# Row sums on VectorE alone with two split transfers per chunk, and four store buffers in the projections

### What is the reference?

```python
# layer 0: the adjacency with its row sums
A_prime = a * A;  A_prime[diag] += 1 - a
out = relu((A_prime / A_prime.sum(axis=1)[:, None]) @ x @ W.T + b)
# layer 1
out = relu(adj @ (x @ kernel) + bias)
# layer 2: normalized diffusion and a masked softmax of cosine similarities
# layer 3: attention with 4 heads
q, k, v, x_r = x @ Wq + bq, x @ Wk + bk, x @ Wv + bv, x @ Ws + bs
...
```

### What does the change do?

In layer 0, quads 3 and 7 of every chunk but the first are now split as in layer 1 (`SPLIT0`); for them ScalarE and VectorE also make the rounded and the low part of x (`x0_hi`, `x0_lo`) in the first chunk. GpSimd no longer adds partial row sums: VectorE adds both halves of each folded pair to `part` itself. The query and skip stores of the projections have four buffers each instead of two.

```diff
-SPLIT0 = ()
+SPLIT0 = (3, 7)
+SAVES = 4
...
-        pairs = [sb(f"pairs{b}", [P, CW], F32, only0) for b in range(2)]
...
-        skip_out = [sb(f"skip_out{b}", [P, CW], F32, prep) for b in range(2)]
-        q_out = [sb(f"q_out{b}", [P, 2, CW], F32R, prep) for b in range(2)]
+        skip_out = [sb(f"skip_out{b}", [P, CW], F32, prep) for b in range(SAVES)]
+        q_out = [sb(f"q_out{b}", [P, 2, CW], F32R, prep) for b in range(SAVES)]
...
-        splits = [quad(0, j, q) for j in range(NC) for q in SPLIT0]
+        splits = [quad(0, j, q) for j in range(1, NC) for q in SPLIT0]
...
-        TREE = 3
+        TREE = 15
+        TREE_AT = (0, 3, 7, 11)
...
# PE, linear
-                    pe.wait_ge(part_added, (GROUPS - 1) * (j + 1))
+                    pe.wait_ge(tree_done, TREE * (j + 1))
...
# ACT, chunk j of layer 0
                 for q in range(NQD):
                     split_high(0, j, q)
+                    if j == 0:
+                        m = slice(CW * q, CW * q + CW)
+                        act.wait_ge(x_loaded[q], 16)
+                        act.copy(x0_hi[:, m], xa[:, m]).then_inc(x0_hi_done, 1)
...
# POOL
-            def add_sums(j, groups):
-                for g in groups:
-                    pool.wait_ge(tree_done, TREE * (GROUPS * j + g + 1))
-                    if g > 1:
-                        pool.wait_ge(part_added, (GROUPS - 1) * j + g - 1)
-                    pool.tensor_tensor(part[j % 2][:, :], part[j % 2][:, :], pairs[(3 * j + g) % 2][:, :], ALU.add)\
-                        .then_inc(part_added, 1)
...
# DVE, row_sums
+                t0, t1 = tree[:, :, 0, :], tree[:, :, 1, :]
+                p = part[j % 2][:, :].rearrange("p (h n) -> p h n", h=2)
                 if k == 0:
                     wait(dve, lin_mm[0], j - 1)
-                    dst = part[j % 2]
+                    dve.tensor_tensor(p, t0, t1, ALU.add).then_inc(tree_done, 1)
                 else:
-                    wait(dve, part_added, 3 * j + k - 2)
-                    dst = pairs[(3 * j + k) % 2]
-                dve.tensor_tensor(dst[:, :].rearrange("p (h n) -> p h n", h=2),
-                                  tree[:, :, 0, :], tree[:, :, 1, :], ALU.add).then_inc(tree_done, 1)
+                    dve.tensor_tensor(p, p, t0, ALU.add).then_inc(tree_done, 1)
+                    dve.wait_ge(tree_done, n + 3)
+                    dve.tensor_tensor(p, p, t1, ALU.add).then_inc(tree_done, 1)
...
# DVE, chunk j of layer 0, after row_sums(j, k)
+                    if j == 0:
+                        for q in (2 * k, 2 * k + 1):
+                            m = slice(CW * q, CW * q + CW)
+                            dve.wait_ge(x0_hi_done, q + 1)
+                            dve.tensor_tensor(x0_lo[:, m], xa[:, m], x0_hi[:, m].bitcast(F32), ALU.subtract)\
+                                .then_inc(x0_lo_done, 1)
                     for q in (2 * k, 2 * k + 1):
                         split_low(0, j, q)
...
# projections: ACT and DVE
-                wait(act, q_saved[c], 8 * (j - c))
+                wait(act, q_saved[j % SAVES], 16 * (j // SAVES))
...
-                wait(dve, skip_saved[b], 8 * (j - b))
-                plus(j, 8, turned[2], bias_s, skip_out[b][:, :])
+                wait(dve, skip_saved[j % SAVES], 16 * (j // SAVES))
+                plus(j, 8, turned[2], bias_s, skip_out[j % SAVES][:, :])
```

More of the change, by code:

```diff
@@ L269, in graph_layers @@
         x1_lo_done = sem("x1_lo_done")
-        part_added = sem("part_added")
         agg_out = [sem(f"agg_out{l}") for l in range(2)]
@@ L315, in graph_layers @@
         x3c_in = [sem(f"x3c_in{j}") for j in range(NC)]
-        q_saved = [sem(f"q_saved{b}") for b in range(2)]
-        skip_saved = [sem(f"skip_saved{b}") for b in range(2)]
+        q_saved = [sem(f"q_saved{b}") for b in range(SAVES)]
+        skip_saved = [sem(f"skip_saved{b}") for b in range(SAVES)]
         q_in = [sem(f"q_in{h}") for h in range(HEADS)]
@@ L419, in quad @@
             return NQD * (NC * l + j) + q
-        splits = [quad(0, j, q) for j in range(NC) for q in SPLIT0]
+        splits = [quad(0, j, q) for j in range(1, NC) for q in SPLIT0]
+        N_SPLIT0 = len(splits)
         splits += [quad(1, j, q) for j in range(NC) for q in range(NQD)]
         split_no = {g: k for k, g in enumerate(splits)}
-        N_SPLIT0 = NC * len(SPLIT0)
-        TREE = 3
+        TREE = 15
+        TREE_AT = (0, 3, 7, 11)
         def slot(g):
@@ L435, in ring_before @@
         def ring_before(k):
-            depth = HI0 if k < N_SPLIT0 + HI0 else HI
+            if N_SPLIT0 <= k < N_SPLIT0 + HI0:
+                return splits[max(n for n in range(N_SPLIT0) if ring(n) == ring(k))]
+            depth = HI0 if k < N_SPLIT0 else HI
             if N_SPLIT0 + HI0 <= k < N_SPLIT0 + HI:
@@ L452, in projections_over @@
             eng.wait_ge(pp_mm, PPM * NC)
-            for b in range(2):
-                eng.wait_ge(q_saved[b], 16 * NC // 2)
-                eng.wait_ge(skip_saved[b], 16 * NC // 2)
+            for b in range(SAVES):
+                eng.wait_ge(q_saved[b], 16 * NC // SAVES)
+                eng.wait_ge(skip_saved[b], 16 * NC // SAVES)
         def one(ap):
@@ L475, in load_quad @@
                     if g - RAW < NQD * NC:
-                        sp.wait_ge(tree_done, TREE * ((g - RAW) // 2) + 1)
+                        sp.wait_ge(tree_done, TREE * ((g - RAW) // NQD) + TREE_AT[(g - RAW) % NQD // 2] + 1)
                 src = a_cols[2 * j:2 * j + 2, :, q * QT:(q + 1) * QT, :].rearrange("h p m n -> p h m n")
@@ L576, in _ @@
             for j in range(NC):
-                b = j % 2
+                b = j % SAVES
                 sp.wait_ge(pp_dve, PPD * j + 3)
@@ L645, in aggregate @@
                         pe.wait_ge(x1_lo_done, q + 1)
-                    if l == 0 and j == 0:
-                        pe.wait_ge(x0_lo_done, q * GROUPS // NQD + 1)
+                    if l == 0 and j == 1:
+                        pe.wait_ge(x0_lo_done, NQD)
                     h = high[ring(split_no[g])]
@@ L982, in split_high @@
                     if l == 1 and j == 0 and q >= HI0:
-                        act.wait_ge(tree_done, TREE * GROUPS * NC)
-                        act.wait_ge(part_added, (GROUPS - 1) * NC)
+                        act.wait_ge(tree_done, TREE * NC)
                     act.copy(high[ring(k)][:, :, :, :], raw[:, slot(g), :, :, :]).then_inc(high_done, 1)
@@ L1120, in project @@
                 act.activation(k_out[c][:, 0, :], turned[1][:, :], ACT.Identity, bias=bk[:, :]).then_inc(pp_act, 1)
-                wait(act, q_saved[c], 8 * (j - c))
+                wait(act, q_saved[j % SAVES], 16 * (j // SAVES))
                 act.wait_ge(pp_mm, PPM * j + 3)
-                act.activation(q_out[c][:, 0, :], turned[0][:, :], ACT.Identity, bias=bq[:, :]).then_inc(pp_act, 1)
+                act.activation(q_out[j % SAVES][:, 0, :], turned[0][:, :], ACT.Identity, bias=bq[:, :]).then_inc(pp_act, 1)
                 if j + 1 < NC:
@@ L1240, in row_norm @@
                 pool.tensor_tensor(ssq[:, 2, :], ssq[:, 0, :], half[:, 0:1].to_broadcast([P, CT]), ALU.pow).then_inc(rn_pool, 1)
[L1242 to L1248, removed]
+            for j in range(NC):
+                norm_root(0, j)
             pool.wait_ge(lin_chain[0], CHAIN01[0] * NC)
@@ L1400, in row_sums @@
             def row_sums(j, k):
-                n = TREE * (GROUPS * j + k)
+                n = TREE * j + TREE_AT[k]
                 g = quad(0, j, 2 * k)
@@ L1644, in _ @@
                     finish2(HC - 1)
-                low_part(j, 2, turned[0], bq, q_out[b])
+                low_part(j, 2, turned[0], bq, q_out[j % SAVES])
                 for h in range(3, HEADS):
```

### What does the profiler show before the change?

How to read it: one execution, slowest core, us unless ns; L and a number is a source line. 1 busy time by engine, 2 the same in 40 slices (tenths; PEclk the granted TensorE clock), 3 DMA queues, 4 the chain that set the end, 5 groups by cost and what they waited for, 6 DMA issues and landing times.

```text
span 1971.1 us, 39747 instructions
## 1 busy us (share of the span) xinstructions
PE 1933.0 (98%) x14592; PEld 1501.5 (76%) x14592; DVE 1661.9 (84%) x3390; ACT 1520.3 (77%) x2073; POOL 1076.4 (55%) x707
## 2 busy tenths in 40 slices
PE   8999999999999999999899999999999999999998
PEld 3444478877999999998577877777777777787776
DVE  4999899999888888888678888888888888888886
ACT  0000167757878878876599999999999999999997
POOL 1322253344888888888655646455555555555420
PEclk9999999999999999999899999999999999999999
DMA  9988899969888888885623323223232232322300
GB/s 355 332 293 305 287 337 364 354 249 323 286 289 287 288 291 283 291 282 185 237 77 99 92 77 93 79 85 100 66 98 78 81 100 71 100 71 81 101 14 7
DMA packets 121869, 368.94 MB, mean 187 GB/s; under 512 B 10992, under 2 KB 36336, under 8 KB 121680
## 3 DMA queue, kind: packets, MB, share of 16 engines
q1 hardware_dynamic: 120816, 364.37, 54.9%
q0 software_dynamic: 720, 1.97, 0.3%
q10 hardware_dynamic: 144, 0.07, 0.0%
HBM read 355.88 MB, written 10.49 MB: 186 GB/s over the span
## 4 chain that ended last, share of the span: by engine, by line
PE 82%; DVE 9%; POOL 2%; DMA 2%; ACT 2%; issue 2%; SPq 1%; DVEq 0%; ACTq 0%; POOLq 0%
PE turned L887 22%; PE pair L870 13%; PE sums L904 12%; PE pair L666 9%; PE turned L738 5%; DVE low L1426 5%; PE pair L628 3%; PE pair L630 3%; PE pair L629 3%; PE turned L755 1%; PE turned L754 1%; PE turned L763 1%; PE sums L755 1%; PE sums L754 1%; PE sums L763 1%
## 5 line engine op out<-in xcount | busy, mean ns | idle before, releaser
L887 PE MATMUL turned<-ident,score 128*128 128x128 f32 x4096 | 524.0, 274 | 0.7 <-ACT probt L1149 0.7
L1140 ACT ACTIVATE score<-score,negmax 128x2048 f32<-128x2048 f32 x256 | 514.3, 2016 | 7.1 <-DVE negmax L1684 7.1
L887 PEld LDWEIGHTS turned<-ident,score 128*128 128x128 f32 x4096 | 472.3, 141 | 56.3 <-issue 1.7
L1149 ACT COPY probt<-turned 128x512 f32<-128x512 f32 x832 | 431.0, 601 | 28.4 <-PE turned L887 28.4
L1266 POOL TENSOR_TENSOR mix_lo<-mix,mix_hi 128x512 fp32r<-128x512 f32 x248 | 317.4, 1307 | 82.1 <-ACT mix_hi L1067 82.1
L870 PE MATMUL pair<-keys,qs 128*128 128x512 f32 x1024 | 340.6, 434 | 3.7 <-ACT keys L1128 2.5
L1671 DVE CUSTOM_DVE_ANT_0 score<-pair,mask 128x1024 f32<-128x1024 f32 x256 | 305.1, 1220 | 34.0 <-PE pair L870 32.6
L1671 DVE CUSTOM_DVE_ANT_0 score<-pair,xb 128x1024 f32<-128x1024 f32 x256 | 305.1, 1220 | 32.5 <-PE pair L870 32.3
L1312 POOL TENSOR_SCALAR mask<-rows 128x1024 bf16<-128x1024 f32 x64 | 232.4, 3631 | 86.9 <-DMA rows<-in_adj_rows 83.8
L1558 DVE SCALAR_TENSOR_TENSOR mix<-cols,dis,turned 128x256 f32<-128x256 f32 x512 | 220.0, 475 | 62.4 <-PE sums L763 31.7
L1312 POOL TENSOR_SCALAR xb<-rows 128x1024 bf16<-128x1024 f32 x64 | 232.4, 3631 | 66.6 <-DMA rows<-in_adj_rows 63.6
(11 more groups left out here) (159 smaller groups left out, 3309.5 us busy)
## 6 DMA issues: line engine op xcount, KB each, us to landing
rows<-in_adj_rows SPq DMA_DIRECT2D x256, 512.0 KB, 5.1
raw<-in_adj_cols SPq DMA_DIRECT2D x127, 1024.0 KB, 5.2
cols<-in_adj_cols SPq DMA_DIRECT2D x128, 512.0 KB, 4.5
qs<-q_dram SPq DMA_DIRECT2D x128, 64.0 KB
q_dram<-q_out SPq DMA_DIRECT2D x8, 512.0 KB, 7.4
rest_in<-rest_dram SPq DMA_DIRECT2D x16, 256.0 KB, 6.5
xa<-in_x SPq DMA_DIRECT2D x8, 256.0 KB, 10.3
keep_xt<-in_x_t SPq DMA_DIRECT2D x8, 256.0 KB, 4.8
```

What stands on the lines that cost most here:

```text
L887: mm = pe.transpose(turned[slot][:, m * P:(m + 1) * P], score[s % 2][:, t * P:(t + 1) * P], ident[:, :])
L1140: act.activation(score[s % 2][:, m], score[s % 2][:, m], ACT.Exp, bias=negmax3[:, s % 2:s % 2 + 1], accum_out=den3[:, h, half_, i:i + 1]). ...
L1149: act.copy(probt[:, 4 * q:4 * q + 4, i * P:(i + 1) * P], turned[bank_no[STEPS * jj + s, q] % 3][:, :].rearrange("p (m n) -> p m n", m=4))\
```

### What were the times without the change?

| what | value |
|---|---|
| median of 3 runs | 1977.62 us (1977.56 to 1978.13) |
| the profiled execution | 1972.9 us |
| its span | 1971.1 us |
| TensorE busy | 1933.0 us, 98% |
| VectorE busy | 1661.9 us, 84% |
| ScalarE busy | 1520.3 us, 77% |
| GpSimd busy | 1076.4 us, 55% |
| float32 matmuls of layer 0 (L666) in the chain that ended last | 9.5% of the span |
| VectorE, first low part of layer 1 starts | 244.02 us |

### Faster or slower?

The kernel now needs 0.94% more time.

The changed kernel took 1997.41 us (median of 4 runs, 1996.36 to 1997.75) against 1977.71 us before in the same comparison; the ratio is 1.0094, 95% interval 1.0082 to 1.0105. The change costs 19.7 us, almost 1%.

A forecast was written before the change was run, and what follows sets the result against it. VectorE was to replace TensorE as layer 0's bound, at 30.9 us per chunk against 29.25 us. 1977.6 + 23 (layer 0's delay) - 4 (projections) = 1997 us, range 1986 to 2004 us.

The forecast's parts named there:

- VectorE's load per chunk: Layer 0: 24.3 us without GpSimd's additions, plus 4.4 us of low parts and 2.2 us of additions, 30.9 us.
- The base of 24.3 us: Layer 0: VectorE's chunk summed from its timeline, with GpSimd's additions out of the way, before low parts and added additions.
- TensorE's own pace with two split transfers: Layer 0: split transfers of 2.57 us against 3.45 us save 1.8 us per chunk; TensorE alone would need 27.5 us.
- The start: Layer 0, chunk 0: three sums of 4.9 us, eight low parts of 0.6 us, 1 to 2 us waiting: 50 us.
- The delay at layer 1's first low part: After chunk 0, seven chunks of 30.9 us end at 266 to 267 us, against 244.0 us before: 23 us later.
- GpSimd's additions stretch VectorE's operations: Layer 0: GpSimd's additions stretch a few VectorE operations, up to 1.9 us for the normalization.
- Layer 1 is unchanged and keeps that delay.: Layer 1: it adds nothing and passes on layer 0's delay of 23 us.
- The projections: Projections: four buffers remove store waits in the last four chunks, about 5 us, some 4 us of it reaching the end.
- The strongest way to the other side: Layer 0: VectorE runs shorter or overlaps more, TensorE paces at 27.5 us; saves 12 plus 4 us, 1962 us; faster: 0.06.

The follow-up runs named there:

- the row sums alone: Kernel before with only the row-sum additions moved from GpSimd to VectorE, no split transfers, two store buffers: 1976.68 us, ratio 0.9991.

### Why was the prediction right?

The main cause of the loss: splitting two transfers per chunk gave VectorE more work than it gave TensorE relief, and with that VectorE became the engine that sets the pace of layer 0. A chunk went from 29.25 us (TensorE's) to 30.52 us (VectorE's), and TensorE lost 12 us more by the middle of the second chunk, where it first had to wait for VectorE. With 2.2 us of VectorE's additions per chunk left out of the changed kernel, and nothing else changed, the chunk took 28.35 us and the whole kernel 18.6 us less, 1978.84 us; that shows it.

- **VectorE's load per chunk, forecast 30.9 us from a sum of durations.** Measured 30.52 us. The base of 24.3 us was 0.4 us too large: without the extra additions the chunk was 28.35 us, and less the two low parts (4.4 us) that leaves 23.95 us. The additions cost 30.52 - 28.35 = 2.17 us, as forecast (2.2 us). What mattered was that the sum was made for the engine that was not the bottleneck. In the kernel with the additions moved and no splits VectorE waited 2.81 us per chunk for TensorE; that is the room it had, and the two low parts need 4.4 us. The Trainium skill, "VectorE: DVE Perf Modes", section "The perf-mode tier table (the rule you actually need)", gives 2293 ns for a float32 `tensor_tensor` of 2048 elements and puts that form at 1×, its slowest tier. The trace agrees with the figure: 2.28 us for the low part.
- **TensorE's own pace with two split transfers, forecast 27.5 us per chunk.** Missed by 0.4 us: with VectorE's load lowered TensorE ran its chunks in 27.87 us. The forecast took 0.214 us per matmul from 131 matmuls in 28 us of layer 1, but 12 of those are short ones of 128 columns. A split transfer takes 2.72 us, not 2.57 us, and two of them save 1.4 us per chunk, not 1.8 us. The forecast total didn't depend on this term, as VectorE was the bound; the forecast of the other outcome, 1962 us, did.
- **The start, forecast to end chunk 0 on VectorE at 50 us.** The next chunk began at 50.38 us. The forecast didn't say how this reaches TensorE: chunk 1's first split transfer found its low part missing for 9.78 us, and the linear part behind it began at 64.35 us instead of 52.43 us. VectorE had begun that chunk at 50.28 us before, so it was no later now, but TensorE hadn't needed its output there. So 12 of the 21 us arise by the middle of the second chunk. From there to the last linear part within layer 0, six chunks on, the lag grew from 11.9 us to 18.7 us (246.64 against 227.95 us), by 0.4 us in the first of them and 1.27 us in each of the others. The remaining 2.6 us lie in the last half chunk and the step into layer 1. In the forecast this was one sum along VectorE, so it came out near the total without telling these apart.
- **The delay at layer 1's first low part, forecast 23 us.** Measured 21.3 us. VectorE's chunks were 0.4 us shorter than forecast, 50.38 + 7 x 30.52 = 264.0 us, and the step into layer 1 took 1.3 us more, to 265.31 us.
- **GpSimd's additions stretch VectorE's operations.** Right, and two runs give the price: with the splits but the additions still on GpSimd a chunk was 31.38 us; with the same VectorE instructions per chunk and GpSimd's additions gone it was 28.35 us. The difference of 3.03 us is the normalization (3.04 against 1.11 us) and one row-sum addition (3.38 against 2.28 us). To free VectorE of this for 2.17 us of own additions is worth 0.86 us per chunk once VectorE is the bound, and nothing while TensorE is: with the additions moved but no splits the kernel took 1976.68 us, within the error of the kernel before. The Trainium skill, "SBUF — State Buffer", section "SBUF: two separate sides", says that VectorE and GpSimd share one pair of ports: whichever of a GpSimd operation and a VectorE operation with two inputs in SBUF starts first holds it for its whole instruction, while the other is blocked. The trace agrees: with the splits and GpSimd's additions, such an addition, 1368 ns on the mean before, took 3.27 us beside VectorE's low part.
- **"Layer 1 is unchanged and keeps that delay."** This missed in the traces: layer 1 added 6.3 us (27.6 against 21.3 us). 2.1 us of it arose in its first chunk, where VectorE waited 2.77 us for TensorE's row sums instead of 0.67 us. The granted clock was 0.83 from 264 to 284 us, and before 0.91 from 244 to 264 us. With one VectorE addition less the clock was 1.00 from 250 to 270 us and this wait 0.63 us. That the clock is the cause is likely, but no run changed it alone. The other 4.1 us or so go with a single long GpSimd operation that also appears with the store buffers alone, so they aren't the change's. The profiled execution of before lacked it, which would make the spans differ by more than the medians.
- **The projections, forecast 4 us.** Measured 3.1 us with the four store buffers alone (interval about 0.4 to 4 us), and 3.4 us between the traces (27.66 to 24.24 us later). The waits between the chunks went as forecast; the landing of the last stores, which layer 3 waits for, takes part of it back.
- **The strongest way to the other side, a faster kernel with TensorE at 27.5 us per chunk.** It didn't come: TensorE had 1.4 us less to do per chunk, but waited about 1.0 us for each steady low part.

The parts also add up in the timed medians: the splits alone cost 28.5 us, the stores give 3.1 us, and moving the additions beside the splits gives 7 x 0.86 = 6.0 us (6.5 us between the two traces at layer 1's first low part): 28.5 - 3.1 - 6.0 = 19.4 us, against 19.7 us measured. The agreement is closer than the parts are known. The mechanism was right; of the terms, layer 0 was 1.7 us too large, the 2.1 us of layer 1's first chunk were left out, and the gain in the projections was 0.9 us too large. With the measured terms the sum is 21.3 + 2.1 - 3.1 = 20.3 us. So the closeness of the total (1997 and 1997.41 us) owes something to errors that offset each other, and is partly luck.

### What carries over to other kernels?

When work is taken from the engine that sets the pace, add up what the change puts on the engine next to it, chunk by chunk, before looking at the gain: here 1.4 us of relief for TensorE came with 4.4 us on a VectorE that was 94% busy in layer 0. Look at the start of the stage by itself: an engine that begins late is harmless until another must wait for its output, and the first such hand-over pays the whole lag. Moving a helper's additions to a busy engine can pay when the two stretch each other, but only once that engine is the bound.

### What did the runs show of the hardware?

The first of layer 1's eight GpSimd power operations on `ssq` (128x4 values) took about 11.97 us in four of the six profiled executions looked at (the kernel after, the stores alone, the splits alone, one addition less) and 1.03 us in the other two (before, the row sums alone). The next six took 3.16 us and the last 1.17 us in the kernels before and after. GpSimd's operation in the kernel before, then GpSimd's, ScalarE's and VectorE's timelines of the kernel after at that point:

```profile
291.05 1.03 POOL L1240 TENSOR_TENSOR ssq<-ssq,half 128x4 f32<-128x4 f32 x1
```

```profile
314.49 11.97 POOL L1237 TENSOR_TENSOR ssq<-ssq,half 128x4 f32<-128x4 f32 x1
341.15 3.16 POOL L1237 TENSOR_TENSOR ssq<-ssq,half 128x4 f32<-128x4 f32 x1
```

```profile
326.55 1.28 ACT L1002 ACTIVATE xn<-xa,ssq 128x128 f32<-128x128 f32 x4 [6.10 <-POOL ssq L1237]
```

```profile
329.66 2.29 DVE L1419 TENSOR_TENSOR low<-raw,high 128x2048 fp32r<-128x2048 f32 x1 [4.09 <-ACT high L986]
```

ScalarE waits 6.10 us for it before it rounds the next transfer, and VectorE then 4.09 us for that. From the first low part to the first masked score of layer 2 the kernel before took 196.9 us without the long operation, and the kernel with the store buffers alone, which is the same there, 201.1 us with it. These 4.2 us would be part of the spread of 1972 to 1981 us over the runs of before, if the operation is long in some of them and short in others; only the profiled executions show it. What makes the operation long was not settled.
